# Row sums on GpSimd, 32-column value tiles, four score banks and eight probability buffers in a non-local attention stage

**Trace summary.** How to read it: one execution, slowest core, us unless ns; L and a number is a source line. 1 busy time by engine, 2 the same in 40 slices (tenths; PEclk the granted TensorE clock), 3 DMA queues, 4 the chain that set the end, 5 groups by cost and what they waited for, 6 DMA issues and landing times. The chain is left out here.

```text
span 855.3 us, 15663 instructions; the slowest of 8 cores (845.0 to 855.3 us)
## 1 busy us (share of the span) xinstructions
PE 699.0 (82%) x6543; PEld 353.1 (41%) x6543; DVE 537.2 (63%) x875; ACT 335.6 (39%) x716; POOL 149.5 (17%) x69
## 2 busy tenths in 40 slices
PE   7999999999998887999575387688966878873477
PEld 3632332233226665677433253233334323323355
DVE  2646666656437677899927654856584685578425
ACT  2224444444445266666223343066224235602113
POOL 4000000000002004888800000230040040012200
PEclk7789999999998998999986787999998899996559
DMA  3200000000000000000000000000000000000001
GB/s 63 62 18 1 1 2 2 1 1 1 1 1 1 2 2 1 3 3 3 2 1 0 1 2 0 1 1 0 1 1 0 1 0 1 1 0 0 2 2 40
DMA packets 14937, 4.84 MB, mean 6 GB/s; under 512 B 13267, under 2 KB 14867, under 8 KB 14867
## 3 DMA queue, kind: packets, MB, share of 16 engines
q1 hardware_dynamic: 13981, 3.67, 2.0%
q10 hardware_dynamic: 886, 0.16, 0.1%
HBM read 3.02 MB, written 0.80 MB: 4 GB/s over the span
## 5 line engine op out<-in xcount | busy, mean ns | idle before, releaser
L358 DVE TENSOR_REDUCE nl_part<-nl_banks 112x1 f32<-112x448 f32 x196 | 112.3, 619 | 86.8 <-PE nl_banks L202 86.3
L329 ACT ACTIVATE nl_probs<-nl_banks 128x448 f32<-128x448 f32 (+1 forms) x175 | 85.9, 541 | 115.7 <-PE nl_banks L243 115.7
L202 PE MATMUL nl_banks<-nl_phi,nl_theta 32*112 32x448 f32 x392 | 98.9, 594 | 0.0
L234 PE MATMUL nl_banks<-nl_theta,nl_phi 32*128 32x448 f32 (+1 forms) x350 | 95.8, 600 | 0.0
L257 PE MATMUL nl_banks<-nl_probs,nl_g 128*33 128x448 f32 (+1 forms) x350 | 86.8, 556 | 0.0
L925 POOL TENSOR_TENSOR nodes<-tri_area,tri_v2s 128x1792 f32<-128x1792 f32 x20 | 79.8, 4026 | 17.9 <-ACT tri_area L763 9.4
L925 DVE TENSOR_TENSOR tri_area<-tri_area,tri_banks 128x1792 f32<-128x1792 f32 x36 | 71.1, 2013 | 3.4 <-ACT tri_banks L829 3.2
L1279 PE MATMUL gat_banks<-gat_gather,nodes 128*64 128x98 f32 (+1 forms) x448 | 46.8, 361 | 28.4 <-POOL nodes L1485 14.3
L1480 POOL TENSOR_TENSOR nodes<-tokens,gat_rows 128x896 f32<-128x896 f32 x8 | 16.7, 2084 | 265.9 <-DVE tokens L1562 265.9
L1291 PE MATMUL gat_banks<-gat_xg,gat_wqk 128*128 128x480 f32 (+2 forms) x80 | 42.9, 626 | 12.4 <-DVE gat_xg L1511 12.4
L1279 PEld LDWEIGHTS gat_banks<-gat_gather,nodes 128*64 128x64 f32 x448 | 29.1, 164 | 54.4 <-issue 26.9
(11 more groups left out here) (233 smaller groups left out, 1176.2 us busy)
## 6 DMA issues: line engine op xcount, KB each, us to landing
out_dram<-fft_Y SPq DMA_DIRECT2D x8, 98.0 KB
gat_wvp<-in_graph_wvp_dram SPq DMA_DIRECT2D x2, 192.0 KB
nl_x_in<-in_x_dram SPq DMA_DIRECT2D x1, 320.0 KB
nl_x_in<-in_x_dram SPq DMA_DIRECT2D x1, 304.0 KB
nl_x_in<-in_x_dram SPq DMA_DIRECT2D x2, 128.0 KB, 3.7
gat_wqk<-in_graph_wqk_dram SPq DMA_DIRECT2D x1, 256.0 KB
fft_tab<-in_dft_dram SPq DMA_DIRECT2D x1, 146.0 KB, 2.2
tri_wo<-in_L_conv_Wo_dram SPq DMA_DIRECT2D x8, 8.0 KB
```

The lines of the kernel that those rows point to most:

```text
L202: mm = pe.matmul(bank[0:TT, 0:NQ], projected[THETA][r:r + D, q:q + TT], projected[PHI][r:r + D, kc * NQ:(kc + 1) * NQ], start=True, stop=True)
L234: pe.matmul(at_of(c, m), projected[PHI][r:r + D, m * P:m * P + KT[m]], projected[THETA][r:r + D, cols], start=True, stop=False)
L329: act.activation(probs[0:KT[m], i % 4, :], ps[0:KT[m], S_BANKS[i % 3], 0:NQ], ACT.Exp).then_inc(probs_ready, 1)
L358: dve.tensor_reduce(part[:, t, kc:kc + 1], ps[0:TT, BANK[n], 0:NQ], AX.X, ALU.max).then_inc(dve_out, 1)
```

**Starting point.**

- Time, median of 3 runs: 854.19 us (853.9 to 857.05)
- The profiled execution's own time: 857.14 us
- Span of its slowest core: 855.3 us (the eight cores: 845.0 to 855.3 us)
- Busy over the span: TensorE, VectorE, ScalarE, GpSimd: 699.0, 537.2, 335.6, 149.5 us
- Matmuls of the non-local stage, first scores to last: 41.5 to 255.2 us
- Busy from 90 to 130 us: TensorE, VectorE, ScalarE, GpSimd: 40.00, 24.45, 17.82, 0.00 us
- Granted TensorE clock, 0 to 21, 21 to 42, 42 to 64, 64 to 230 us: 0.76, 0.79, 0.81, 1.00

**Reference program.**

```python
theta = jnp.einsum('bnc,cd->bnd', xf, w_theta) + b_theta
phi = jnp.einsum('bnc,cd->bnd', xf, w_phi) + b_phi
g = jnp.einsum('bnc,cd->bnd', xf, w_g) + b_g
f = jax.nn.softmax(jnp.einsum('bnd,bmd->bnm', theta, phi), axis=-1)
y = jnp.einsum('bnm,bmd->bnd', f, g)
out = jnp.einsum('bnd,do->bno', y, w_out) + b_out
return x + out.reshape(b, h, w, -1)
```

**Modification.** The value products take 32 columns without the column of ones, for four key tiles at a time on the four column groups of the array. GpSimd adds the probability tiles 0 to 21 of a chunk up in `added`; a job "Z" then forms the row sums by four products with a block of ones (the sum tile and the key tiles 22 to 24), a ScalarE copy takes them out, and the output job "Y" has two products for each 112 tokens in place of one. There are four banks of scores instead of three and eight probability buffers instead of four; one bank holds the values of a chunk instead of two in turn. The maxima of the next chunks are given out two to a pair of keys (three to the last of a chunk), and twelve more of them, with the projections of `g` in four parts, lie in the opening part of the stage. Nine more warming products of TensorE stand there. The weights come laid out with their biases, in three transfers instead of ten, and VectorE's clearing of their buffers goes.

```diff
-    G = 15
+    G_PARTS = [range(0, 7), range(7, 14), range(14, 20), range(20, NK)]
...
+    QUADS = (NK + 3) // 4
+    quad = lambda q: range(4 * q, min(4 * q + 4, NK))
+    ADDED = 22
+    PROBS = 8
...
+    AHEAD = 3
...
         early += [("T", c + 1)] * (c + 1 < QC) + [("P", (PHI, c))] + [("A", (0, c - 1, t)) for t in range(PER)]
-    early += [("A", (0, QC - 1, t)) for t in range(PER)] + [("P", (THETA, 1)), ("G", 0), ("G", 1), ("R", 0)]
+        early += [("G", c // 2 - 1)] * (c % 2 == 0) + [("P", (THETA, 1))] * (c == 2)
+        early += [("A", (1, c - QC + AHEAD, t)) for t in range(PER)] * (c >= QC - AHEAD)
+    early += [("A", (0, QC - 1, t)) for t in range(PER)] + [("G", 3), ("R", 0)]
     beside = [[] for _ in range(UNITS + 1)]
+    ahead = [("A", (c, kc, t)) for c in range(1, QC) for kc in range(QC) for t in range(PER)][AHEAD * PER:]
+    for n in range(UNITS):
+        many = 3 if n % PAIRS == PAIRS - 1 else 2
+        beside[n], ahead = ahead[:many], ahead[many:]
+    assert not ahead
...
+            beside[first + PAIRS - 3].append(("R", c + 1))
...
-        beside[min(first + PAIRS + 2, UNITS)].append(("Y", c))
-    ahead, PAIRS_AHEAD = [("A", (c, kc, t)) for c in range(1, QC) for kc in range(QC) for t in range(PER)], QC * PER // 2
...
+            beside[first + 2].append(("P", (THETA, c + 2)))
+        beside[first + PAIRS].append(("Z", c))
+        beside[min(first + PAIRS + 3, UNITS)].append(("Y", c))
...
+    S_BANKS, SIDE_BANKS, Y_BANK = (0, 1, 2, 3), (4, 5, 7), 6
+    R_BANK = 5
+    BANK = [R_BANK if n == len(early) - 1 else n % 8 if n < len(early) else SIDE_BANKS[(n - len(early)) % 3] for n in range(len(JOBS))]
+    place = {job: n for jobs in beside for n, job in enumerate(jobs)}
+    GROUP = [None if what != "A" else m[2] % 4 if n < len(early) else (2, 3, 1)[place[what, m]] for n, (what, m) in enumerate(JOBS)]
...
+        wg, wo = sb("wg", [C + 1, D]), sb("wo", [P, 2, C + 1])
...
+        probs, added, ones = sb("probs", [P, PROBS, NQ]), sb("added", [P, 2, NQ]), sb("ones", [P, D])
...
+        y, ysum = sb("y", [P, 2, PER * 2, ROW]), sb("ysum", [P, 2, PER * 2, ROW])
...
-                        pe.wait_ge(w_in, 16 * 4)
+                        pe.wait_ge(w_in, 16)
...
-                    tiles = range(G) if m == 0 else range(G, NK)
-                    pe.wait_ge(wg_in, 16 * 2)
-                    pe.wait_ge(made, MADE)
-                    pe.wait_ge(act_out, emptied(AT["T", QC - 1])[1])
+                    tiles = G_PARTS[m]
+                    pe.wait_ge(wg_in, 16)
+                    pe.wait_ge(act_out, emptied(AT["T", min(2 * m + 1, QC - 1)])[1])
                     for t in tiles:
-                        mm = pe.matmul(bank[0:KT[t], (t - tiles[0]) * A:(t - tiles[0] + 1) * A], xT[:, t * P:t * P + KT[t]], wg[:, :], start=True, stop=True)
+                        mm = pe.matmul(bank[0:KT[t], (t - tiles[0]) * D:(t - tiles[0] + 1) * D], xT[:, t * P:t * P + KT[t]], wg[:, :], start=True, stop=True)
...
+                    pe.wait_ge(act_out, emptied(AT["Z", m])[1])
                     for k in range(PER):
-                        mm = pe.matmul(bank[:, k * (C + 1):(k + 1) * (C + 1)], y[:, m % 2, 2 * k:2 * k + 2, :].rearrange("p r w -> p (r w)"), wo[:, :], start=True, stop=True)
+                        for w, of in enumerate((y, ysum)):
+                            mm = pe.matmul(bank[:, k * (C + 1):(k + 1) * (C + 1)], of[:, m % 2, 2 * k:2 * k + 2, :].rearrange("p r w -> p (r w)"), wo[:, w, :], start=(k + w == 0), stop=(k == PER - 1 and w == 1))
+                if what == "Z":
+                    pe.wait_ge(probs_ready, tile_of(m, NK - 1) + 1)
+                    pe.wait_ge(adds_done, adds_of(m, ADDED - 1))
+                    for k, (rows, tile) in enumerate([(P, added[:, m % 2, :])] + [(KT[t], probs[0:KT[t], tile_of(m, t) % PROBS, :]) for t in range(ADDED, NK)]):
+                        mm = pe.matmul(bank[32 * k:32 * k + D, 0:NQ], ones[0:rows, :], tile, start=True, stop=True)
...
-                    if i < 3:
+                    if i < 4:
                         free(S_BANKS[i])
                     else:
-                        pe.wait_ge(probs_ready, i - 2)
+                        pe.wait_ge(probs_ready, i - 3)
...
+            def values(c, q):
...
+                tiles = quad(q)
+                pe.wait_ge(probs_ready, tile_of(c, tiles[-1]) + 1)
+                if (c, q) == (0, 0):
+                    pe.wait_ge(act_out, emptied(AT["G", len(G_PARTS) - 1])[1])
+                    free(Y_BANK)
+                if c and q == 0:
+                    pe.wait_ge(y_ready, c)
+                for k, m in enumerate(tiles):
+                    mm = pe.matmul(ps[32 * k:32 * k + D, Y_BANK, 0:NQ], g[0:KT[m], m, :], probs[0:KT[m], tile_of(c, m) % PROBS, :], start=(q == 0), stop=(m + 4 >= NK))
                 mm.then_inc(pv_done, 1)
...
-            for n in range(WARMING):
-                pe.matmul(ps[:, 7, :], warm[:, 0:P], warm[:, :], start=True, stop=True)
-            for n in range(len(early)):
+            warming(WARMING)
+            for n in range(2):
                 side_job(n)
-            pe.wait_ge(wo_in, 64)
+            warming(WARM_AT_P)
+            for n in range(2, len(early) - 1):
+                side_job(n)
             scores(0)
+            free(Y_BANK)
+            warming(WARM_AT_R)
+            side_job(len(early) - 1)
+            pe.wait_ge(wo_in, 16)
             less_maxima(0)
...
-                for j in jobs[:2]:
-                    side_job(j)
+                for j in jobs:
+                    if JOBS[j][0] == "A":
+                        side_job(j)
                 if n + 1 < UNITS:
                     less_maxima(n + 1)
-                if n < UNITS:
-                    values(n)
-                for j in jobs[2:]:
-                    side_job(j)
+                if n < UNITS and (n % PAIRS % 2 or n % PAIRS == PAIRS - 1):
+                    values(n // PAIRS, n % PAIRS // 2)
+                for j in jobs:
+                    if JOBS[j][0] != "A":
+                        side_job(j)
...
-            for t, w, v in ((w4[THETA], w_theta, b_theta), (w4[PHI], w_phi, b_phi)):
-                act.dma_start(t[0:C, :, :], w.unsqueeze(1).broadcast_to([C, 4, D])).then_inc(w_in, 16)
-                act.dma_start(t[C:C + 1, :, :], v.unsqueeze(0).unsqueeze(0).broadcast_to([1, 4, D])).then_inc(w_in, 16)
-            act.wait_ge(cleared, 2)
-            act.dma_start(wg[0:C, 0:D], w_g).then_inc(wg_in, 16)
-            act.dma_start(wg[C:C + 1, 0:D], b_g.unsqueeze(0)).then_inc(wg_in, 16)
-            for r in (0, 64):
-                act.dma_start(wo[r:r + D, 0:C], w_out).then_inc(wo_in, 16)
-                act.dma_start(wo[r + D:r + A, 0:C], b_out.unsqueeze(0)).then_inc(wo_in, 16)
             act.preload_act_table_set("natural_log_exp_and_others")
+            act.dma_start(w8[:, :, :], w_both).then_inc(w_in, 16)
+            act.dma_start(wg[:, :], w_g).then_inc(wg_in, 16)
+            act.dma_start(wo[:, :, :], w_out).then_inc(wo_in, 16)
...
+                if what == "Z":
+                    if m >= 2:
+                        act.wait_ge(side_mm, AT["Y", m - 2] + 1)
+                    act.activation(ysum[:, m % 2, :, 0:W], bank[:, 0:NQ].rearrange("p (r w) -> p r w", w=W), ACT.Copy).then_inc(act_out, 1)
...
                         i = tile_of(c, m)
                         act.wait_ge(score_mm, i + 1)
-                        if i >= 4:
-                            act.wait_ge(pv_done, unit_of(i - 4) + 1)
-                        act.activation(probs[0:KT[m], i % 4, :], ps[0:KT[m], S_BANKS[i % 3], 0:NQ], ACT.Exp).then_inc(probs_ready, 1)
+                        if i >= PROBS:
+                            act.wait_ge(pv_done, values_of(i - PROBS) + 1)
+                            cb, mb = divmod(i - PROBS, NK)
+                            if mb < ADDED:
+                                act.wait_ge(adds_done, adds_of(cb, mb))
+                            else:
+                                act.wait_ge(side_mm, AT["Z", cb] + 1)
+                        act.activation(probs[0:KT[m], i % PROBS, :], ps[0:KT[m], S_BANKS[i % 4], 0:NQ], ACT.Exp).then_inc(probs_ready, 1)
...
-                dve.wait_ge(pv_done, (c + 1) * PAIRS)
-                for r in (0, 64):
-                    ins = dve.tensor_copy(y[r:r + A, c % 2, :, 0:W], ps[r:r + A, 6 + c % 2, 0:NQ].rearrange("p (r w) -> p r w", w=W))
-                ins.then_inc(y_ready, 1)
+                dve.wait_ge(pv_done, (c + 1) * QUADS)
+                dve.tensor_copy(y[:, c % 2, :, 0:W], ps[:, Y_BANK, 0:NQ].rearrange("p (r w) -> p r w", w=W)).then_inc(y_ready, 1)
...
+            for c in range(QC):
+                to = added[:, c % 2, :]
+                for m in range(1, ADDED):
+                    pool.wait_ge(probs_ready, tile_of(c, m) + 1)
+                    if m == 1 and c >= 2:
+                        pool.wait_ge(side_mm, AT["Z", c - 2] + 1)
```

(107 more changed lines are left out.)

**Estimate beforehand.** The prediction took GpSimd's additions to bound the non-local stage: 147 x 1.2 = 176 us against 213.7 us, 37 us of gain, small start and end effects cancelling. 854 - 37 = 817 us, range 800 to 838.

**Effect.** The edit cost 7.1% of the run time.

The changed kernel takes 921.6 us (median of 5 runs, 915.4 to 926.7) against 854.5 us before (853.9 to 857.1): 1.071 times as long, 95% interval 1.066 to 1.077. In some executions of any of these kernels one die runs at a lower clock and the time is longer; all ratios in this text leave those out, so a ratio can differ a little from the quotient of two medians. In the profiled execution the spans of the cores are 889.8 to 914.4 us at mean granted clocks of 0.831 to 0.862; before they were 845.0 to 855.3 us at 0.896 to 0.904.

What follows compares the result with a forecast made beforehand.

Steps and rivals of the forecast that it cites:

- the slowest link: Non-local stage: GpSimd's chain of 21 dependent additions a chunk, 1.2 us each, bounds it at 25 us a chunk, 176 us.
- the shared memory: GpSimd's additions in the stage: sharing memory with VectorE could make them 1.5 us each, shrinking the gain to nothing.
- The strongest way to a slower kernel: Stage: TensorE, waiting on GpSimd, gets the lower clock; near 3 us a pair, 39 us a chunk, near 914 us; slower 0.04.
- TensorE's work: Stage, with jobs beside it: about 1.4 to 1.6 us for a pair of keys, some 20 to 22 us for a chunk.
- The value products did halve: Value products of the stage: four tiles beside each other should halve the 0.95 us that a pair's values take.
- the expected gain: Whole stage: from 213.7 us to 176 us, leaving 37 us of gain.
- The earlier first scores: Stage's opening: earlier weights and spread projections of g may start them 1 to 3 us sooner; moved maxima and longer end offset that.

**Why the prediction was wrong.**

The main cause of the measured 1.071: once a chunk VectorE turns the row maxima of the next chunk into bf16 pieces, by a reduction, three casts and two subtractions one behind the other. While GpSimd adds, two or three of these steps take about 1 us each instead of 0.165 to 0.185 us, and the chain takes 3.0 to 3.7 us instead of 1.24 us. Behind it TensorE stands once a chunk, on the slowest core six times for 0.7 to 3.7 us, 12 us in all (1.87, 0.72, 1.96, 1.66, 2.31 and 3.74), and after each stand the granted clock is 0.50 (1.2 GHz) for some 7 to 65 us, after 1.00 (2.4 GHz) before it. The kernel before with nothing but such additions, which no engine waits for, took 930.6 us (1.083 times); the changed kernel without them took 874.0 us (1.014 times), with one stand left, of 1.9 us at the last chain, and the lower clock behind it through the last chunk.

- **The forecast made GpSimd the slowest link: 147 additions of about 1.2 us, 25 us for a chunk, 37 us gained.** The size was right (1136 ns for one), the role was wrong. The changed kernel's list of waits has no wait of ScalarE for GpSimd, and with additions that nobody waits for it still took 912.0 us, 1.057 times the time before, of the 1.071. Waits for GpSimd showed only when the maxima were given out so that no stall came ahead: 2.0 us at the end of the first chunk on two cores (0.8 us on a third) and 5.4 us at the end of the last chunk on all eight.
- **It asked only what GpSimd's additions last, not what they do to VectorE.** It named the shared memory, but as a way in which the additions might get slower. They did not; VectorE's short steps did: the second and third cast of a chain went from 185 to 1032 ns in the median. This is the step that failed. The Trainium skill, "SBUF — State Buffer", section "Who interferes with whom", says that a cast in VectorE's two-port mode, and a VectorE operation with two SBUF inputs against a GpSimd instruction that reads SBUF, block against GpSimd for a whole instruction, and that tensor_reduce does not. The trace agrees: casts go up to 1.05 us and some subtractions of two SBUF tiles to 1.15 us, while the reduction at the head of the chain stays at 0.18 us; in which mode the casts ran no row says.
- **The strongest way to a slower kernel was the lower clock, near 914 us.** That is what came, at 921.6 us, with a chance of 0.04. The forecast had TensorE wait for GpSimd; it waited for VectorE. That the times lie near each other is chance: 914 us was worked out for the lower clock all through the stage, and the clock was low in parts of it. A longer chain alone, without additions on GpSimd, took 918.9 us; with the maxima jobs given out so that none stands behind the chain, all additions kept, the clock held at 1.00 on six of eight cores from 76 to 236 us and the time was 884.0 us.
- **It took TensorE's work as 1.4 to 1.6 us for a pair of key tiles and 20 to 22 us for a chunk.** Without additions, at the full clock, two plain pairs take 3.58 us (87.64 to 91.22 us on core 0, from one group of value products to the next), 1.79 us for a pair, and a chunk 29.27 us against 30.37 us before; TensorE has no gap in these pairs. The value products did halve (0.89 us for two pairs, where one pair took 0.88 us), but the rest of a pair went from 1.14 to 1.35 us; what lengthens it no run separates. In the sum: 13 x 1.79 = 23.3 us, 1.7 us for the row sums' products, 1.9 us for the doubled output products (1.1 us before), 1.0 us for a projection, the rest for the rows' product and third maxima jobs. So even undisturbed this part had only 1.1 us a chunk to give. With no additions and no stall the kernel took 0.995 times the time before, the interval touching 1: the expected gain was not there to be lost.
- **The earlier first scores came:** 36.5 to 38.2 us on the eight cores against 39.2 to 45.6 us. A few microseconds, given back many times over.

What stays open: how much of a gap brings the clock down, and what brings it back. On the slowest core of the changed kernel a stand of 0.72 us was followed by some 37 us at the lower clock and one of 1.96 us by some 7 us. In the kernel without additions a stand of 1.92 us ahead of the last chunk was followed by over 45 us, and no run separated these cases. The steps of the chain were not tried on operands outside SBUF, since all eight PSUM banks are in use at once.

**What to carry to other kernels.**

An engine off the critical path is not free: before moving work to an idle GpSimd, look which short VectorE operations run beside it, and what stands behind them in order. Price a wait of TensorE by the clock that follows it, not by its own length: here six stands of 12 us in all went with last scores that came 60 us later (315.4 us against 255.2 us). And before counting what a change saves on an engine that is "always busy", add up that engine's work per round from the rows; if the sum is near the round's length, cutting a wait loop gives little (here 1.1 us of 30.37 us).

**What had not been expected.**

An addition of 1136 ns made a cast of 185 ns take 1032 ns in the median, and three such waits in a chain cost 1.96 us of TensorE's time. The lower clock could outlast the stand by far: without additions it was 0.50 to 0.53 from 216 to 264 us on core 0, over an entire chunk in which TensorE counts as busy in every window.
